# Attention with a dense mask and a top-2 expert layer: stack halves moved within SBUF, mask bounds moved to GpSimd, residual and w1 work split

## What was changed

- The second halves of the stacks: each stack gets four transfers straight from the q or k parts in SBUF to its groups in SBUF, without the DRAM tensor and the wait between. For this the rows of q and k are in the order (row in head, head) instead of (head, row in head), which is done on the weights, the biases and the selection matrices.
- Mask bounds: VectorE keeps those of adjacency loads 2 and 5 (in steps 1 and 7) of its former five (0, 1, 2, 3, 7); GpSimd makes the other six, one chunk of 512 at a time (loads 0 and 1 before anything else in its loop, then 3, then 4, and the chunks 12 to 15 in its steps 6, 7, 8 and 10).
- GpSimd's residual term is split: the sum with the output bias comes behind the first four chunks of bounds, the sum with beta in its step 11; `pick_rows` goes from step 11 to 14.
- w1 is loaded in two halves, the second between adjacency loads 4 and 5, which both come ahead of the q stack; GpSimd makes two of the four w1 pieces before its loop and two in steps 4 and 5.

```diff
--- before.py
+++ after.py
@@ -61,9 +61,10 @@
 
 SPLIT_W2 = (5, 6, 11, 14)
 RELU_IN_PSUM = (*range(3, E), *range(E + 2, NQ * E))
-BOUND_AT = {0: 1, 1: 2, 2: 3, 10: 7}
-BOUNDS_BY_POOL = (4, 5, 6)
-BOUND_BY_POOL_AT = {6: 5, 8: 6}
+BOUND_AT = {1: 2, 7: 5}
+BOUNDS_BY_POOL = (0, 1, 3, 4, 6, 7)
+BOUND_BY_POOL_AT = {6: 12, 7: 13, 8: 14, 10: 15}
+W1_PARTS_AT = {4: 2, 5: 3}
 W2_PARTS_AT = {11: 0, 15: 1, 16: 2, 17: 3}
 LAG_PV, LAG_LN, LAG_INV, LAG_NORM = 2, 2, 2, 3
 
@@ -198,7 +199,7 @@
         s_x = [sem(f"s_x{i}_loaded") for i in range(2)]
         s_consts, s_rows = sem("s_consts_loaded"), sem("s_rows_loaded")
         s_adj = [sem(f"s_adj{i}_loaded") for i in range(ADJ_LOADS)]
-        s_w1, s_b2 = sem("s_w1_loaded"), sem("s_b2_loaded")
+        s_w1, s_b2 = [sem(f"s_w1_{i}_loaded") for i in range(2)], sem("s_b2_loaded")
         s_w2 = [sem(f"s_w2_{i}_loaded") for i in range(W_PIECES)]
 
         s_set, s_ident, s_pick, s_wp, s_ties = (sem(f"s_{n}") for n in ("set", "ident", "pick", "weight_parts", "ties"))
@@ -210,7 +211,6 @@
         s_hi, s_lo, s_v = sem("s_qk_upper"), sem("s_qk_lower"), sem("s_v")
         s_turned = sem("s_heads_turned")
         s_stA, s_stD = sem("s_stacks_by_act"), sem("s_stacks_by_dve")
-        s_kept = [[sem(f"s_{n}_{part}_in_dram") for part in ("hi", "lo")] for n in "qk"]
         s_stk, s_stq = sem("s_stack_k_end"), sem("s_stack_q_end")
         s_xb, s_xnb = sem("s_x_beta"), sem("s_xn_bo")
 
@@ -266,13 +266,13 @@
 
                 for lower, ready in enumerate((s_hi, s_lo)):
                     sp.wait_ge(ready, count)
-                    sp.dma_start(t["parts"][which, lower], parts[which][lower][:, QC:].bitcast(F32))\
-                        .then_inc(s_kept[which][lower], 16)
-                for lower in range(2):
-                    sp.wait_ge(s_kept[which][lower], 16)
                     for g in ((lower, lower + 2) if which else (2 * lower, 2 * lower + 1)):
                         sp.dma_start(stack[which][DH * g:DH * (g + 1), :, QC:].bitcast(F32),
-                                     t["parts"][which, lower].rearrange("(h r) c -> r h c", h=H)).then_inc(done, 16)
+                                     parts[which][lower][:, QC:].bitcast(F32)).then_inc(done, 16)
+
+            def load_w1(i):
+                experts = slice(E // 2 * i, E // 2 * (i + 1))
+                sp.dma_start(w_raw[:, experts, :], t["w1"][:, experts, :]).then_inc(s_w1[i], 16)
 
             def load_w2(i):
 
@@ -286,12 +286,12 @@
             load_adj(1)
             load_adj(2)
             load_adj(3)
-            sp.dma_start(w_raw[:, :, :], t["w1"]).then_inc(s_w1, 16)
+            load_w1(0)
             stack_end(1, 3, s_stk)
             load_adj(4)
+            load_w1(1)
+            load_adj(5)
             stack_end(0, 4, s_stq)
-            load_adj(5)
-            sp.wait_ge(s_stq, STACK_LOADS * 16)
             load_adj(6)
             load_adj(7)
             for i in range(W_PIECES):
@@ -365,16 +365,16 @@
 
             def weight_parts(n):
                 second, i = divmod(n, W_PIECES)
-                pool.wait_ge(s_w2[i] if second else s_w1, 16)
+                pool.wait_ge(s_w2[i] if second else s_w1[i * W_EXPERTS // (E // 2)], 16)
                 experts = slice(W_EXPERTS * i, W_EXPERTS * (i + 1))
                 into_parts(w_raw[:, experts, :], [part[:, experts, :] for part in w_parts[second]], n)
 
-            def make_bound(i):
-
-                qc, k = chunk_of(i * ADJ_KT)
-                pool.wait_ge(s_adj[i], 16)
-                pool.tensor_scalar(bound[:, qc, k:k + ADJ_KT, :], adj[:, qc, k:k + ADJ_KT, :], 0, HALF,
-                                   ALU.is_equal, ALU.subtract).then_inc(s_boundp, 1)
+            def make_bound(g):
+
+                qc, k = chunk_of(g)
+                pool.wait_ge(s_adj[g // ADJ_KT], 16)
+                pool.tensor_scalar(bound[:, qc, k, :], adj[:, qc, k, :], 0, HALF, ALU.is_equal, ALU.subtract)\
+                    .then_inc(s_boundp, 1)
 
             def pick_rows():
 
@@ -393,7 +393,7 @@
             pool.memset(turns.bitcast(F32), 0.0).then_inc(s_turns, 1)
             pool.wait_ge(s_turns, 1)
             pool.wait_ge(s_ident, 1)
-            ident_h = ident[:, :].rearrange("p (h r) -> p h r", h=H)
+            ident_h = ident[:, :].rearrange("p (r h) -> p h r", h=H)
             for out in (turns_q[:, :, 0:2, :], turns_q[:, :, 4:6, :], turns_k[:, :, 0:5:2, :]):
                 pool.tensor_scalar(out, ident_h.unsqueeze(2).to_broadcast([P, H, out.shape[2], DH]), 1.0, 0.0,
                                    ALU.mult, ALU.add).then_inc(s_turns, 1)
@@ -410,6 +410,9 @@
                 pool.wait_ge(s_ob, 1)
                 pool.tensor_tensor(xn[:, :, :], xn[:, :, :], out_bias[:, :].unsqueeze(1).to_broadcast([P, TB, D]), ALU.add)\
                     .then_inc(s_xnb, 1)
+
+            def add_beta():
+
                 pool.tensor_tensor(xall[:, :, :], xall[:, :, :], row(R_BETA).unsqueeze(1).to_broadcast([P, TB, D]),
                                    ALU.add).then_inc(s_xb, 1)
 
@@ -420,16 +423,26 @@
                 pool.wait_ge(s_x2h, 2)
                 pool.tensor_tensor(lower[:, :], x2s[:, :], upper[:, :].bitcast(F32), ALU.subtract).then_inc(s_x2l, 1)
 
+            pool.wait_ge(s_xn, 4)
+            for g in range(0, 4):
+                make_bound(g)
             residual_terms()
             pool.tensor_tensor(gate_bias[:, :], row(R_BG, E), row(R_BIAS, E), ALU.add).then_inc(s_gb, 1)
-            for n in range(W_PIECES):
+            for g in range(6, 8):
+                make_bound(g)
+            for n in range(2):
                 weight_parts(n)
-            make_bound(BOUNDS_BY_POOL[0])
+            for g in range(8, 10):
+                make_bound(g)
             for i in range(LAG_NORM + 1, G + LAG_NORM):
                 if i == 15:
                     pool.wait_ge(s_x2, 1)
                 add_context(i - LAG_NORM)
+                if i in W1_PARTS_AT:
+                    weight_parts(W1_PARTS_AT[i])
                 if i == 11:
+                    add_beta()
+                if i == 14:
                     pick_rows()
                 if i == 12:
                     shift_and_scale(0)
@@ -919,11 +932,11 @@
             def clip(g, pair):
 
                 qc, k = chunk_of(g)
-                if g % ADJ_KT == 0 and pair == 0:
+                if pair == 0:
                     if g // ADJ_KT in BOUNDS_BY_POOL:
-                        dve.wait_ge(s_boundp, BOUNDS_BY_POOL.index(g // ADJ_KT) + 1)
-                    else:
-                        dve.wait_ge(s_bound, min(g // ADJ_KT + 1, 5))
+                        dve.wait_ge(s_boundp, ADJ_KT * BOUNDS_BY_POOL.index(g // ADJ_KT) + g % ADJ_KT + 1)
+                    elif g % ADJ_KT == 0:
+                        dve.wait_ge(s_bound, list(BOUND_AT.values()).index(g // ADJ_KT) + 1)
                 if g >= 2:
                     dve.wait_ge(s_p, 2 * (g - 2) + pair + 1)
                 dve.wait_ge(s_S, 2 * g + pair + 1)
@@ -1067,7 +1080,6 @@
             norm1(1)
             dve.wait_ge(s_consts, 16)
             lower_part(0, 0, pctx[0], 1)
-            make_bound(0)
             lower_part(1, 0, sc[1][:, 0, :], 2)
             copy_stack(0, 1)
             copy_stack(1, 1)
@@ -1162,11 +1174,12 @@
 
     arr = np.ascontiguousarray
     cols = lambda a: np.asarray(a).reshape(-1, P).T
+    by_row = lambda w: np.asarray(w).reshape(H, DH, -1).swapaxes(0, 1).reshape(D, -1)
     shared = {
 
         "consts": arr(np.concatenate(
-            [cols(L0_gnn_bq)] + [np.asarray(w).T for w in (L0_gnn_Wq, L0_gnn_Wk, L0_gnn_Wv, L0_gnn_Wo)]
-            + [cols(L0_gnn_bk), cols(L0_gnn_bv), cols(L0_ffn_b1), np.asarray(L0_ffn_Wg)], axis=1)),
+            [by_row(L0_gnn_bq)] + [np.asarray(w).T for w in (by_row(L0_gnn_Wq), by_row(L0_gnn_Wk), L0_gnn_Wv, L0_gnn_Wo)]
+            + [by_row(L0_gnn_bk), cols(L0_gnn_bv), cols(L0_ffn_b1), np.asarray(L0_ffn_Wg)], axis=1)),
         "rows": arr(np.concatenate([np.asarray(a) for a in (
             L0_gnn_bo, L0_gnn_gamma, L0_gnn_beta, L0_ffn_bg, L0_ffn_bias)])),
 
@@ -1181,7 +1194,6 @@
     nc = bacc.Bacc("TRN2", target_bir_lowering=False, num_devices=1)
     tensors = {n.removeprefix("in_"): nc.dram_tensor(n, a.shape, mybir.dt.from_np(a.dtype), kind="ExternalInput").ap()
                for n, a in in_maps[0].items()}
-    tensors["parts"] = nc.dram_tensor("qk_parts", (2, 2, D, QC), F32, kind="Internal").ap()
     tensors["comb"] = nc.dram_tensor("comb_rows_dram", (E, QC), F32, kind="Internal").ap()
     tensors["out"] = nc.dram_tensor("out_dram", (D, N), F32, kind="ExternalOutput").ap()
     build(nc, tensors)
```

## What the kernel has to compute

```python
# x: (8, 1024, 128), adj: (1024, 1024) int32, 4 heads of 32, 8 experts, hidden 256
def gnn(x):                                    # on layernorm(x)
    q, k, v = (heads(x @ W.T + b) for ...)     # (B, 4, 1024, 32)
    scores = clip(q @ k^T / sqrt(32), -10, 10) # per 128-key chunk
    scores = where(adj == 0, -10, scores)
    attn = softmax(scores within the chunk of 128 keys)
    ctx = sum over the 8 chunks of attn @ v
    return layernorm(ctx @ Wo.T + bo + x) * gamma + beta
def ffn(x):                                    # on layernorm(x)
    logits = x @ Wg + bg + bias                # top 2 of 8, softmax over the two
    return sum_e combine[:, e] * (relu(x @ W1[e] + b1[e]) @ W2[e] + b2[e])
x = x + gnn(layernorm(x)); x = x + ffn(layernorm(x))
```

## Baseline

| | before |
|---|---|
| time, median of 3 | 136.88 us (136.85 to 136.9) |
| profiled execution: time, span of slowest core | 136.97 us, 135.2 us |
| PE / DVE / ACT / POOL busy | 93% / 80% / 75% / 68% |
| from 35 to 45 us: PE, DVE, ACT, POOL busy | 10.00, 9.87, 9.99, 6.69 of 10 us |
| from 15 to 25 us | 8.35, 9.08, 6.27, 9.75 of 10 us |
| HBM read, written | 12.55 MB, 1.61 MB |
| granted TensorE clock | 1.00 in every slice |

### One profiled run, no edit

One profiled execution on the slowest core, in us unless ns is written; L12 is line 12 of the kernel. 1 busy time (PEld: TensorE's weight loads), 2 busy tenths in 40 slices (PEclk: granted clock), 3 DMA queues, 4 the chain that ended last, 5 costly groups with the idle time before them and its releaser, 6 DMA issues.

```text
span 135.2 us, 2134 instructions; the slowest of 8 cores (134.3 to 135.2 us)
## 1 busy us (share of the span) xinstructions
PE 125.2 (93%) x669; PEld 74.0 (55%) x669; DVE 108.5 (80%) x213; ACT 102.0 (75%) x168; POOL 92.0 (68%) x81
## 2 busy tenths in 40 slices
PE   5979968999999999998989999999999999999990
PEld 5946546323333333522334646686788667888860
DVE  1488979999999999999984757599956375989980
ACT  3137665899999997898987299389897399688821
POOL 7220699949449999929946969979969345533570
PEclk9999999999999999999999999999999999999999
DMA  4989836987969950000000001792000006910002
GB/s 113 236 175 339 316 126 184 186 261 178 235 150 250 179 178 1 0 0 0 7 0 0 0 2 14 126 257 78 2 0 0 0 16 170 308 58 0 0 2 78
DMA packets 6555, 14.29 MB, mean 106 GB/s; under 512 B 752, under 2 KB 1408, under 8 KB 6416
## 3 DMA queue, kind: packets, MB, share of 16 engines
q1 hardware_dynamic: 6544, 14.16, 39.5%
HBM read 12.55 MB, written 1.61 MB: 105 GB/s over the span
## 4 chain that ended last, share of the span: by engine, by line
PE 48%; DVE 18%; issue 15%; POOL 12%; ACT 5%; ACTq 0%; POOLq 0%; DVEq 0%
PE scores L637 12%; DVE clipped L931 6%; POOL ctxs L357 6%; PE pden L678 6%; PE misc L571 5%; PE pden L681 3%; PE pctx L678 3%; PE scores L509 2%; PE pden L519 2%; PE pctx L529 2%; DVE st L958 2%; DVE weighted L1121 2%; ACT relu L797 1%; PE scores L489 1%; POOL pick L385 1%
## 5 line engine op out<-in xcount | busy, mean ns | idle before, releaser
L453 POOL TENSOR_TENSOR hid_lo<-weighted,hid_hi 128x512 fp32r<-128x512 f32 x23 | 29.8, 1320 | 13.5 <-ACT hid_hi L805 13.5
L931 DVE SCALAR_TENSOR_TENSOR clipped<-scores,adj 128x1024 f32<-128x1024 f32 x32 | 37.8, 1215 | 1.4 <-PE scores L509 1.2
L744 ACT ACTIVATE probs<-clipped 128x1024 f32<-128x1024 f32 x32 | 33.6, 1054 | 5.7 <-DVE clipped L931 4.9
L357 POOL TENSOR_TENSOR ctxs<-ctxs,part_ctx 128x512 f32<-128x512 f32 x14 | 18.3, 1310 | 10.6 <-DVE part_ctx L946 7.4
L509 PE MATMUL scores<-stack_q,stack_k 128*128 128x512 f32 x64 | 20.3, 427 | 2.7 <-DVE clipped L931 2.3
L509 PEld LDWEIGHTS scores<-stack_q,stack_k 128*128 128x128 f32 x64 | 10.4, 188 | 17.2 <-DVE clipped L931 11.5
L805 ACT ACTIVATE hid_hi<-weighted 128x512 fp32r<-128x512 f32 x32 | 18.5, 638 | 0.0
L529 PE MATMUL pctx<-probs,v 128*32 128x512 f32 x128 | 16.7, 594 | 0.5 <-DVE part_ctx L946 0.5
L519 PE MATMUL pden<-probs,ones 128*32 128x512 f32 x128 | 17.0, 604 | 0.0
L797 ACT ACTIVATE scores<-scores,consts 128x512 f32<-128x512 f32 x22 | 13.7, 666 | 2.9 <-PE scores L637 2.9
L1121 DVE TENSOR_TENSOR weighted<-scores,spread 128x512 f32<-128x512 f32 x22 | 14.0, 679 | 1.8 <-DMA spread<-comb_rows_dram 1.6
(11 more groups left out here) (165 smaller groups left out, 210.3 us busy)
## 6 DMA issues: line engine op xcount, KB each, us to landing
adj<-in_adj SPq DMA_DIRECT2D x8, 512.0 KB, 7.3
spread<-comb_rows_dram SPq DMA_DIRECT2D x12, 256.0 KB, 6.0
w_raw<-in_w SPq DMA_DIRECT2D x1, 1024.0 KB, 13.6
stack_k<-qk_parts SPq DMA_DIRECT2D x4, 256.0 KB, 4.3
stack_q<-qk_parts SPq DMA_DIRECT2D x4, 256.0 KB, 5.0
w_raw<-in_w SPq DMA_DIRECT2D x4, 256.0 KB, 8.8
xall<-in_x SPq DMA_DIRECT2D x2, 256.0 KB, 3.9
out_dram<-lnden SPq DMA_DIRECT2D x4, 128.0 KB, 3.9
```

The lines of the kernel that those rows point to most:

```text
L357: pool.tensor_tensor(ctxs[qc][:, :], ctxs[qc][:, :], part_ctx[g % 2][:, :], ALU.add).then_inc(s_add, 1)
L453: pool.tensor_tensor(hid[n % HIDS][1][:, k, :], act_m[n % HIDS][:, k, :], hid[n % HIDS][0][:, k, :].bitcast(F32), ALU.subtract).then_inc(( ...
L744: act.activation(probs[g % 3][:, heads, :], clipped[g % 2][:, heads, :], ACT.Exp, scale=-CLIP / HALF)\
L931: dve.scalar_tensor_tensor(out=clipped[g % 2][:, heads, :], in0=sc[pair][:, :, :], scalar=HALF, in1=bound[:, qc, k, :].unsqueeze(1).to_bro ...
```

## Timing with the edit

Run time went down by 0.73%.

The changed kernel takes 135.89 us (median of 4, 135.71 to 135.98) against 136.87 us: ratio 0.9927, 95% interval 0.9915 to 0.9939, so 0.98 us faster.

The account below looks back on a forecast made before the run. The prediction took VectorE to set the pace of the attention loop. Gains of 0.85 + 0.2 + 0.1 = 1.15 us off 136.88 gave a forecast of 135.7 us, range 134.7 to 136.9.

Parts of the forecast that it names:

- Load 1's mask, 0.85 us: Attention loop: the VectorE mask of adjacency load 1 lies on the chain of waits, so moving it gains its full 0.85 us.
- Load 0's mask, 0.2 us: Ahead of k_lo: moving this VectorE mask gains only 0.2 us, since TensorE reached k_lo's selection matmuls almost without a gap.
- Load 3's mask, nothing: Attention loop: moving this VectorE mask gains nothing; the chain passes it through TensorE and VectorE would only wait longer.
- Load 7's mask off, load 5's on, 0.1 us: Stretch where VectorE has no gap: one mask leaves, one comes, about 1.0 against 1.2 us, gain 0.1 us.
- VectorE sets the pace of the loop: Attention loop, about 15 to 70 us: VectorE is idle little over a microsecond; savings count only on its chain of waits.
- The transfers within SBUF, nothing: Stack transfers: direct ones bring the second halves earlier, but nothing waited long for them before the change: gain 0.
- GpSimd loses nothing: GpSimd's loop: three more mask pairs, 10.9 us, fit its idle time, with about half a microsecond spare before the ninth sum.
- the predicted sum of 1.15 us: Whole kernel: 0.85 + 0.2 + 0.1 us off 136.88, if the gates and experts behind the loop simply start earlier.

## Review

### Why the prediction was right, and where its account was not

The prediction was 135.7 us with a range of 134.7 to 136.9; the changed kernel takes 135.89, so sign, size and range hold. Its account of the loop was only partly right. Times "from q_lo" below are counted from the start of VectorE's first q_lo, the lower part of q, because the start of everything before it moves from run to run; "the statistics" are VectorE's `st<-xall` of the first block, on which its gates and experts wait.

**Main cause.** VectorE's masks of adjacency loads 0 and 1 were on the path to step 1, and GpSimd makes them while it was idle before. With these two masks moved alone, the kernel before took 135.95 against 136.83 us, ratio 0.9944 (0.9927 to 0.9962) beside 0.9927 (0.9915 to 0.9939) for the whole change. Step 1's clips started 1.32 us earlier in the changed kernel, 1.16 us from q_lo. The two intervals overlap, so what the rest of the change adds in time is not shown. Its traces show steadier cores: the statistics start 55.65 to 56.07 us from q_lo over its eight cores, with the two masks alone 55.70 to 56.81, and before 56.95 to 57.20.

**Load 1's mask, 0.85 us: right.** It stood in the chain of waits of the kernel before with 0.85 us between k_lo, the lower part of k, and step 1's clips, and from the start of k_lo to these clips it was 1.51 us before and 0.66 after.

**Load 0's mask, 0.2 us: right, slightly small.** From the start of q_lo to the first clip it was 4.49 us before and 4.17 after, so 0.32 us.

**Load 3's mask, nothing: right.** With it put back on VectorE the changed kernel kept its ratio of 0.9927. VectorE had waited 1.43 us at that place for others, and the mask of 0.68 us fell into the wait.

**Load 7's mask off, load 5's on, 0.1 us: not settled.** No run did this swap alone. The prediction put them at 1.2 and 1.0 us and counted 0.1; the mask of load 5 took 1.15 us in the changed kernel, the one of load 7 1.25 us before. But each did not count in full. In the changed kernel TensorE was late at that place for the q stack, and the clips behind load 5's mask started 0.92 us after their scores, against 0.87 before without a mask there. Without load 7's mask VectorE waits 0.46 us before the first residual.

**"VectorE sets the pace of the loop": too simple.** VectorE was idle for 2.0 of the 55 us from 15 to 70 us, and in the middle neither TensorE (busy 10.00 of 10 us) nor ScalarE (9.99) had a gap. TensorE's scores of steps 5 and 11 started at 33.26 and 51.13 us, 2.98 us a step with sums and contexts back to back. So time off VectorE in this stretch can come back as a wait, as the 0.46 us did; which of the three engines sets the 2.98 us no run separates. The early masks counted because TensorE was still waiting for VectorE then.

**The transfers within SBUF, nothing: right.** As the only change they gave ratio 1.001 (0.9999 to 1.0021). With the two masks gone as well the traces show a margin used up: with the stacks still going by DRAM, step 4's scores started at 29.34 us on the slowest core though their clip was done at 27.38, and three other cores waited 0.41 to 0.73 us for the k stack (before the change two cores waited 0.41 and 0.47 us there, and their step 5 was no later than the others'); with both parts the scores started at 28.23. Step 5 came 0.95 us sooner from q_lo on the slowest core (20.89 against 21.84), but a mask of load 2 that took 1.16 instead of 1.71 us is in that too. It did not show as time: masks and transfers together took 136.24 us, the masks alone 135.95. The prediction asked who waited for these transfers before the change, not who would when the masks were gone.

**GpSimd loses nothing: this step failed.** The prediction gave GpSimd half a microsecond to spare ahead of its ninth context sum. In the changed kernel it has none from load 4 on: it begins that load's mask when the load lands, 19.33 to 19.69 us from q_lo, and the statistics follow 36.31 to 36.38 us later on all eight cores, with at most 0.45 us of idle time. With load 5 issued behind the q stack the mask began at 19.99 to 20.12 us and the statistics followed at the same distance, 36.31 to 36.36 us. With load 4 issued ahead of the k stack GpSimd waited for VectorE again, and on the five cores whose k stack was in time the statistics started at 55.38 to 55.50 us instead of 55.65 to 56.07. So GpSimd behind load 4 cost the changed kernel some tenths of a microsecond of its early gain. With only masks 0 and 1 and the transfers changed, load 4 landed later still, its mask began at 22.32 us from q_lo, TensorE waited 1.36 us for GpSimd's seventh sum, and of a gain of 1.50 us at step 9 only 0.38 was left at the first output projection.

**A larger gain and a loss that the sum lacked.** On its slowest core the changed kernel was 1.54 us ahead at step 5 (22.44 - 20.90), 0.67 us at step 9 (34.35 - 33.68) and 1.13 us at the statistics (57.20 - 56.07). What lies between is two things. It issues load 5 and half of w1 ahead of the q stack, whose transfers then landed 8.5 to 12.0 us after issue, and TensorE waited 0.83 us for them. With load 5 behind the q stack they landed in 6.5 to 10.4 us and nothing waited; with only the transfers changed, where just load 4 is issued between the two stacks, they landed in 4.3 to 7.7 us. The Trainium skill, in "DMA: Bandwidth & Descriptors", section "Queues, rings and completion order", says that each DMA engine consumes the descriptors of a ring in order; the landings agree with that. But this wait is not what is missing at the end: the four cores without it were 0.65 to 0.87 us ahead of the others at step 9 and only 0.25 to 0.42 at the statistics, about as much as their load 4 was earlier. What is missing at the end is GpSimd's chain. So the predicted sum of 1.15 us came near the measured 0.98 in part by luck: a larger early gain (1.54) and a limit that the sum gave no term.

What stays open: why load 4 lands later when load 5 is issued behind the q stack (0.42 us) and when only masks 0 and 1 and the transfers are changed (2.6 us), each against the changed kernel, and why executions with load 5 behind the q stack reach 137.25 us.

### What to carry to other kernels

Follow the path on past the wait that a change removes: ask which transfer, engine or buffer comes next, and with what margin. Here two masks alone gave most of the gain and the transfers alone nothing, and the engine that took the masks over became the one that ends the loop. Follow such an engine from its last wait to its last result: 36.3 us with hardly a gap can't be shortened by an earlier start elsewhere. An engine without a gap isn't proof of a limit; when several have none, look at whether the other one was waiting for it at that place. Look at more cores than the slowest: those of one execution differ in which wait they have, and that is a comparison for free. A load moved ahead in a queue can be paid by what stands behind it.

### What the runs showed of the hardware

The same VectorE mask (128 x 1024, int32 to float32) took from 0.68 to 2.34 us, depending on what GpSimd did. In the changed kernel it took 0.68 us next to a GpSimd mask (at 21.60 us; GpSimd's pair took 4.15 us instead of 3.81), and 0.68 or 0.69 us at that place on seven of eight cores, 1.15 on one. In the kernel with only masks 0 and 1 moved, where GpSimd was in a tensor_tensor with beta, it took 1.71 us on the slowest core and 2.34 on another: begun at 21.39 and 20.74 us, the two ended at 23.10 and 23.08, some 0.6 us behind a GpSimd sum that ended at 22.5. In the kernel before, next to the w1 parts, it reached 1.44. The Trainium skill, in "SBUF — State Buffer", section "Who interferes with whom", says that VectorE in a two-port mode and GpSimd contend for a shared port pair, and that whichever issues first keeps it for its whole instruction while the other is fully blocked. The long masks agree; the mask of 0.68 us, which began 1.1 us into GpSimd's running pair of masks and wasn't lengthened, does not show a full block of VectorE, and here the measurement decides. So a mask moved to GpSimd also changes the price of those that stay.
